# Cross-attention and mixture of experts: no priming block, x loaded first, the query stack on two queues, two maxima for each score tile

**Profile.** One profiled execution on the slowest core, in us unless ns is written; L12 is line 12 of the kernel. 1 busy time (PEld: TensorE's weight loads), 2 busy tenths in 40 slices (PEclk: granted clock), 3 DMA queues, 4 the chain that ended last, 5 costly groups with the idle time before them and its releaser, 6 DMA issues.

```text
span 789.7 us, 12181 instructions
## 1 busy us (share of the span) xinstructions
PE 698.5 (88%) x4160; PEld 576.8 (73%) x4160; DVE 451.9 (57%) x1135; ACT 348.7 (44%) x668; POOL 376.0 (48%) x363
## 2 busy tenths in 40 slices
PE   4768799999999987608999999999999999999993
PEld 2334455565555644408999999999999999999993
DVE  3675388878888666462554735536446464364431
ACT  2125153544535434024555545455454545554551
POOL 1530113413143135054475775766757667666643
PEclk8779899999999998657999999999999999999997
DMA  5679837766784736114151251522403425122222
GB/s 189 165 148 233 220 61 177 199 153 139 170 236 82 176 72 222 43 42 152 26 158 24 45 144 22 155 32 33 147 20 80 116 29 159 41 33 45 39 32 25
DMA packets 57330, 84.58 MB, mean 107 GB/s; under 512 B 20825, under 2 KB 45331, under 8 KB 54973
## 3 DMA queue, kind: packets, MB, share of 16 engines
q1 hardware_dynamic: 42053, 65.67, 30.5%
q0 software_dynamic: 14784, 17.47, 13.3%
q10 hardware_dynamic: 432, 0.66, 0.2%
HBM read 41.82 MB, written 20.68 MB: 79 GB/s over the span
## 4 chain that ended last, share of the span: by engine, by line
PE 35%; POOL 11%; issue 6%; DVE 2%; ACT 0%; DMA 0%; POOLq 0%; DVEq 0%; ACTq 0%
PE bank L1084 18%; PE bank L1068 15%; POOL out L1236 5%; POOL xin L1211 4%; POOL b2g L1227 2%; DVE ys L1170 1%; PE bank L1052 1%; DVE hl L1180 0%; DMA xin<-rows,near 0%; ACT hh L1126 0%; POOL near L1203 0%; ACT hf L1126 0%; DVE xl L1157 0%; POOLq L1236 0%; ACT xh L1114 0%
## 5 line engine op out<-in xcount | busy, mean ns | idle before, releaser
L1180 DVE TENSOR_TENSOR hl<-hf,hh 128x360 fp32r<-128x360 f32 x192 | 114.5, 602 | 194.8 <-ACT hf L1126 194.8
L1236 POOL DMA_INDIRECT out<-ys,near x72 | 131.9, 1832 | 131.4 <-DVE ys L1170 108.1
L1126 ACT ACTIVATE hh<-bank,b1s 128x360 fp32r<-128x360 f32 x192 | 107.8, 561 | 195.5 <-issue 100.2
L1084 PE MATMUL bank<-w2h,hh 128*120 128x256 f32 x576 | 162.4, 282 | 3.9 <-DVE ys L1170 3.4
L1084 PE MATMUL bank<-w2l,hh 128*120 128x256 f32 x576 | 162.0, 281 | 0.0
L1084 PE MATMUL bank<-w2h,hl 128*120 128x256 f32 x576 | 161.9, 281 | 0.0
L1211 POOL DMA_INDIRECT xin<-rows,near x72 | 97.1, 1349 | 27.5 <-issue 19.5
L1084 PEld LDWEIGHTS bank<-w2h,hh 128*120 128x120 f32 x576 | 104.6, 182 | 6.4 <-issue 5.3
L683 ACT ACTIVATE pr<-bank 102x512 f32<-102x512 f32 (+1 forms) x96 | 55.8, 592 | 117.4 <-PE bank L520 117.0
L1126 ACT ACTIVATE hf<-bank,b1s 128x360 f32<-128x360 f32 x192 | 106.2, 553 | 0.0
L1084 PEld LDWEIGHTS bank<-w2l,hh 128*120 128x120 f32 x576 | 104.7, 182 | 0.0
(11 more groups left out here) (125 smaller groups left out, 988.8 us busy)
## 6 DMA issues: line engine op xcount, KB each, us to landing
qs<-qh SPq DMA_DIRECT2D x96, 128.0 KB, 2.5
w1raw<-w SPq DMA_DIRECT2D x8, 1024.0 KB, 4.8
w2raw<-w SPq DMA_DIRECT2D x8, 1024.0 KB, 8.4
qs<-ql SPq DMA_DIRECT2D x48, 128.0 KB, 2.5
rows<-row SPq DMA_DIRECT2D x8, 528.0 KB, 3.4
xt<-x SPq DMA_DIRECT2D x8, 512.0 KB, 6.2
xr<-x SPq DMA_DIRECT2D x8, 512.0 KB, 5.2
out<-x SPq DMA_DIRECT2D x8, 512.0 KB, 3.1
```

The costliest lines, as they stand in the source:

```text
L1084: mm = pe.matmul(YB[t][0:TT, 0:D], h_[:, m % NH, TT * t:TT * t + TT], w_[eo][:, m, :], start=first, stop=final)
L1126: act.activation(h_[:, m % NH, 0:n], HB[at % 3][:, 0:n], ACT.Gelu_apprx_tanh, bias=b1s[:, e, m:m + 1]).then_inc(s[ready], 1)
L1180: dve.tensor_tensor(hl[:, m % NH, 0:n], hf[:, m % NH, 0:n], hh[:, m % NH, 0:n], ALU.subtract)\
L1236: pool.indirect_dma_start(out[:, :], bass.IndirectOffsetOnAxis(ap=near[eo][:, 3 * c + t:3 * c + t + 1].bitcast(U32), axis=0), ys[0:TT, y0, ...
```

**Starting point.**

- time, median of 3 runs: 792.0 us (790.82 to 792.05)
- profiled execution: its time, its span: 791.45 us, 789.7 us
- TensorE busy, 0 to 16 us: 4.68 us
- TensorE busy, 28 to 48 us; granted clock: 10.34 us; 0.57
- TensorE busy, 60 to 80 us; 80 to 100 us: 17.22 us; 14.43 us
- TensorE busy, 100 to 120 us; 120 to 160 us: 19.47 us; 38.41 us
- TensorE busy, 160 to 340 us; granted clock: 156.26 us; 0.92
- TensorE busy, 340 to 360 us: 2.64 us
- TensorE busy, 360 to 789 us; granted clock: 413.41 us; 0.99
- TensorE idle before L546, waiting for kbm<-k_diag, in 56 to 130 us: 5.5 us, once

**Reference program.**

```python
x = x + xattn(layernorm(x), ctx, ctx, ...)   # x: 4 x 1024 x 256, ctx: 4 x 77 x 256, 16 heads of 16
x = x + ffn(layernorm(x), Wg, W1, b1, W2, b2)
...
scores = jnp.einsum('bhld,bhsd->bhls', q, k) * SCALE
weights = jax.nn.softmax(scores, axis=-1)
...
probs = jax.nn.softmax(xf @ Wg, axis=-1)     # 8 experts
topv, topi = jax.lax.top_k(probs, 2)         # capacity of an expert: 1076 of 4096 tokens
h = jax.nn.gelu(jnp.einsum('ecd,edh->ech', expert_in, W1) + b1[:, None, :])
y = jnp.einsum('ech,ehd->ecd', h, W2) + b2[:, None, :]
```

**Change tried.** The priming block goes: waits compare with the plain count, and the loads and memsets of that block stand at the head of the attention block. There x is loaded right behind the context, before the other weights and the constants. In the step before the first scores, ScalarE issues nine of the 18 copies of the query stack and SyncE the other nine; in all other steps SyncE issues all 18. As a score tile holds keys of two heads only, it gets two one-hot rows and two rows of maxima instead of 16: VectorE writes `nm` by four operations, each of 6 columns in each of the four sub-tiles, instead of one operation of 16 columns, and SyncE copies 2 partitions of 12 rows by two issues, instead of 16 partitions by one issue that repeats each row twelve times.

```diff
-KROWS = 3 * 2 * HD + H
+KROWS = 3 * 2 * HD + 2
...
-            c[96 + GH * g + hl, C_OH + TW * t + p0:C_OH + TW * t + p0 + n] = 1
+            c[96 + hl - j, C_OH + TW * t + p0:C_OH + TW * t + p0 + n] = 1
...
-def after(count, primed=1):
+def after(count, primed=0):
...
-    nm = sb("nm", [P, SUB, H], F32)
-    nmt = sb("nmt", [H, CH], F32R)
+    nm = sb("nm", [P, SUB, 2 * NT], F32)
+    nmt = sb("nmt", [2 * NT, CH], F32R)
...
-    with ExitStack() as start:
-        block = start.enter_context(nc.Block())
-        counts = [*s.values(), *q_stacked, *whole["e"].values(), whole["s_w"], *row_stored]
...
-            sp.dma_start(cx, ctxT).then_inc(cs["ctx"], 16)
-            sp.dma_start(cc[:, 0:P], cst[:, 0:P]).then_inc(cs["ident"], 16)
...
-            prime(act, counts[4::5])
...
-            prime(pe, counts[0::5] + counts[1::5])
...
-            prime(dve, counts[2::5] + counts[3::5])
...
-    QS = 16 * 19
+    QS = 16 * 20
...
+        def sync_first(sp):
+            sp.dma_start(cx, ctxT).then_inc(cs["ctx"], 16)
+            sp.dma_start(xt[:], xv[0]).then_inc(s["x_loaded"], 16)
+
+        def act_first(act):
+            act.dma_start(wkv, watt[:, 0:2]).then_inc(cs["wk"], 16)
+            act.dma_start(bc[:], bcols).then_inc(cs["wk"], 16)
+            act.dma_start(cc[:, 0:P], cst[:, 0:P]).then_inc(cs["ident"], 16)
+            act.dma_start(bv_row[:], brows[0:1, :].to_broadcast([P, D])).then_inc(cs["wk"], 16)
...
-            if ln_on:
+            if ln_on and a_on:
                 sp.wait_ge(s["xn_ready"], after(SUB * (a + 1)))
                 sp.dma_start(xt[:], xv[a + 1]).then_inc(s["x_loaded"], 16)
...
-                for m in range(2):
-                    for t in range(3):
-                        p0, at = 64 * m + HD * t, 2 * (3 * m + t)
-                        for r, src in ((0, qh), (32, qh), (64, ql)):
-                            sp.dma_start(qs[r:r + 32, v, at:at + 2, :].bitcast(F32),
-                                         src[p0:p0 + 32].bitcast(F32)).then_inc(q_stacked[v], 16)
+                for m in range(2 if b_on else 1):
+                    stack_queries(sp, m, v)
...
-                sp.dma_start(qs[96:112, v, :, :].bitcast(F32),
-                             bcast(nmt[:].bitcast(F32).rearrange("h (a c) -> h a c", a=1), [H, NT, CH]))\
-                  .then_inc(q_stacked[v], 16)
+                for r in range(2):
+                    sp.dma_start(qs[96 + r:97 + r, v, :, :].bitcast(F32),
+                                 nmt[NT * r:NT * r + NT, :].bitcast(F32)).then_inc(q_stacked[v], 16)
...
+                    if not b_on:
+
+                        act.wait_ge(s["q_hi"], after(2 * (a + 1)))
+                        act.wait_ge(s["q_lo"], after(2 * (a + 1)))
+                        stack_queries(act, 1, v)
...
-                dve.tensor_scalar(nm[:], mx[:], -1.0, None, ALU.mult).then_inc(s["negmax"], 1)
+                for r in range(2):
+                    for side in range(2):
+                        dve.tensor_scalar(nm[:, :, NT * r + side:NT * r + NT:2].rearrange("p i (g j) -> p i g j", j=3),
+                                          mx[:, :, 8 * side:8 * side + 8].rearrange("p i (g h) -> p i g h", h=GH)
+                                          [:, :, :, r:r + 3], -1.0, None, ALU.mult).then_inc(s["negmax"], 1)
```

More of the change, by code:

```diff
@@ L127 @@
     table near_ready b2g_ready y_ready""".split()
-def prime(eng, semaphores):
-    for one in semaphores:
-        eng.sem_inc(one, 1)
-def after(count, primed=1):
-    return (max(count, 0) if isinstance(count, int) else count) + primed
+def after(count, primed=0):
+    return max(count, 0) + primed
 def build(nc, x, ctxT, watt, wg, bcols, brows, w1, b1, w2, b2, cst, out):
@@ L254, in attention_and_routing @@
     cs = {n: sem("c_" + n) for n in c_names}
-    with ExitStack() as start:
-        block = start.enter_context(nc.Block())
-        counts = [*s.values(), *q_stacked, *whole["e"].values(), whole["s_w"], *row_stored]
-        @block.sync
-        def _(sp):
-            sp.dma_start(cx, ctxT).then_inc(cs["ctx"], 16)
-            sp.dma_start(cc[:, 0:P], cst[:, 0:P]).then_inc(cs["ident"], 16)
[L266 to L270, removed]
-            prime(act, counts[4::5])
[L274 to L278, removed]
-            prime(pe, counts[0::5] + counts[1::5])
-        @block.vector
-        def _(dve):
-            prime(dve, counts[2::5] + counts[3::5])
[L284 to L292, removed]
     xr = sb("xr", [P, SUB, D], F32)
@@ L350, in values, with dve_first, pool_first @@
                               src[:, :, HD * hl:HD * hl + HD]).then_inc(loaded, 16)
+        def sync_first(sp):
[6 more added lines that the diff above has]
+            act.dma_start(bv_row[:], brows[0:1, :].to_broadcast([P, D])).then_inc(cs["wk"], 16)
+            act.wait_ge(cs["fill"], 1)
+            act.activation(ex[:], half[:], ACT.Exp).then_inc(cs["tables"], 1)
+        def dve_first(dve):
+            dve.memset(hi_hot[:], 0.0).then_inc(cs["tables_clear"], 1)
+            dve.memset(table[:], 0.0).then_inc(cs["base_set"], 1)
+            for a in range(2):
+                dve.memset(base[:, a:a + 1], float(CH // 2 * (a - 2))).then_inc(cs["base_set"], 1)
+        def pool_first(pool):
+            pool.memset(half[:], -0.5).then_inc(cs["fill"], 1)
+            pool.memset(lo_hot[:], 0.0).then_inc(cs["tables_clear"], 1)
         def sync_context(sp):
@@ L379, in act_context @@
             act.wait_ge(cs["cst"], 16)
-            act.activation(kst[96:112, :, :], cc[96:112, C_OH:C_OH + NT * TW].rearrange("p (t w) -> p t w", t=NT),
+            act.activation(kst[96:98, :, :], cc[96:98, C_OH:C_OH + NT * TW].rearrange("p (t w) -> p t w", t=NT),
                            ACT.Copy).then_inc(cs["hot"], 1)
@@ L488, in sync_step, with stack_queries @@
                 sp.dma_start(rv[j], row[:, v]).then_inc(row_stored[v], 16)
+        def stack_queries(eng, m, v):
+            for t in range(3):
+                p0, at = 64 * m + HD * t, 2 * (3 * m + t)
+                for r, src in ((0, qh), (32, qh), (64, ql)):
+                    eng.dma_start(qs[r:r + 32, v, at:at + 2, :].bitcast(F32),
+                                  src[p0:p0 + 32].bitcast(F32)).then_inc(q_stacked[v], 16)
         def stationary(sp, c, n, half):
@@ L503, in _ @@
         def _(sp):
+            sync_first(sp)
             steps(sp, sync_step)
@@ L620, in pe_step @@
                 if a_on and t == T_NEGMAX:
-                    pe.wait_ge(s["negmax"], after(a + 1))
+                    pe.wait_ge(s["negmax"], after(4 * (a + 1)))
                     for i in range(SUB):
-                        mm = pe.transpose(banks[2][0:H, P * i:P * i + P], nm[:, i, :], ident)
+                        mm = pe.transpose(banks[2][0:2 * NT, P * i:P * i + P],
+                                          nm[:, i, :], ident)
                     mm.then_inc(s["nmt_psum"], 1)
@@ L701, in act_step @@
                     act.wait_ge(s["nmt_psum"], after(a + 1))
-                    act.activation(nmt[:], banks[2][0:H, :], ACT.Copy).then_inc(s["nmt_ready"], 1)
+                    act.activation(nmt[:], banks[2][0:2 * NT, :], ACT.Copy).then_inc(s["nmt_ready"], 1)
                 if f_on and t == T_EX:
@@ L718, in _ @@
         def _(act):
+            act_first(act)
             steps(act, act_step)
@@ L762, in dve_step @@
             if a_on:
-                dve.wait_ge(s["negmax"], after(a))
+                dve.wait_ge(s["negmax"], after(4 * a))
                 maxima(dve, a, 0)
@@ L939, in _ @@
         def _(dve):
+            dve_first(dve)
             steps(dve, dve_step)
@@ L983, in _ @@
         def _(pool):
+            pool_first(pool)
             steps(pool, pool_step)
```

**Outcome.** The kernel now needs 0.51% less time.

The kernel after took 788.26 us (median of 9 runs, 787.25 to 790.32), the kernel before in the same comparison 792.17 us (9 runs). The ratio is 0.9949, with a 95% interval of 0.9933 to 0.9966: faster by 3.9 us, where 8.5 had been forecast, and outside the forecast range of 779 to 788.

A forecast was written before the change was run, and what follows sets the result against it. The prediction took the start to be bound by a chain of loads and small operations, and TensorE to be nearly always busy from about 100 us. Terms of 6.5 plus 2 gave 8.5 us, so 783.5 us, range 779 to 788.

The forecast's parts named there:

- The first term: From the start to the next query split, which TensorE needs for its maxima: gains about 6 to 6.7 us, summed as 6.5.
- the 2: Next chunk's copy of maxima: removes up to 2.7 us, part perhaps taken back by the key block wait; summed as 2.
- x was to land 4.2 us earlier: Kernel start: x issued near 1.2 us, landing near 6.7 instead of 10.93, about 4.2 us for everything behind it.
- its way to a slower end: Start and each chunk: constants hold up x and weights, extra VectorE operations delay maxima by 0.4 us; 794 us, slower 0.04.
- The small copy of the maxima was to go out without a wait for the queue and to land fast: First scores: queue wait goes, nearly 6 us of landing become 2.5; scores could start near 38 instead of 47.92.
- VectorE's work on the key tiles was to move by 4 us and the next query split by 6 to 6.7: Before the next query split: VectorE's context work leaves 2.33 us of slack, moves by about 4 only, less 0.4.
- The second chunk's copy of maxima was to give up to 2.7 us: Second chunk: up to 2.7 us more removed; the 5.5 us wait for the key block may take part back.
- The smaller copy and the additional VectorE operations were to cancel in later chunks: Later chunks: the smaller copy's gain and the cost of the extra VectorE operations roughly cancel.
- What the front gains was to reach the end: Whole kernel: TensorE is nearly always busy from about 100 us on, so gains at the front should reach the end.

The follow-up runs named there:

- the old front: The kernel after with priming block and late load of x as before, split stack and two maxima kept; 789.61 us, ratio 0.9959 to the kernel before.

**Why the prediction was wrong.**

The main cause of the measured gain: TensorE stops once, where the third chunk's keys are needed, for a 616 KB key block whose load stands far back on SyncE's queue, behind the copies of queries and maxima and the stores of keys. The change had that load issued 5.27 us earlier and landed 4.38 us earlier (89.52 to 85.14 us), and after it both kernels need the same 700 us. With that load moved ahead of twelve stores in the kernel after, the wait fell from 7.0 to 0.3 us and the kernel took 781.0 us instead of 788.3. The predicted gain was 8.5 us, 6.5 up to the maxima of the second chunk and 2 behind them. The first term is the one that failed: those maxima came 2.65 us earlier (52.70 against 55.35). Between them and the landing of the key block another 1.73 were gained, close to the 2. Step by step:

- **x was to land 4.2 us earlier, and everything behind it to move by that: wrong, and the main miss.** x landed 1.95 us earlier (8.98), since its load took 7.8 us, not the 5.5 that were given it. And x was not what the front waits for any more. TensorE's key projection waits for all loads that raise one semaphore, and the last, a row of value biases that it doesn't use, landed at 13.12 us (6.1 before). The projection stands ahead of the transposes of x on TensorE, so the first maxima came only 0.9 us earlier and SyncE's first copy of keys 0.05. The loss that the prediction named as its way to a slower end, large constants issued right behind x that hold up the start, may be what held x and that row; no run moved the constants. With that row taken out of the wait, the projection started at 7.84, the first maxima came another 3.8 us earlier, the key block landed 3.6 us earlier and the kernel took 785.1 us: 3.2 us less in the medians, 1.9 by the ratios (the intervals overlap), so part of what was forecast was there to be had. With the old front and the rest of the change, the kernel took 789.6 us, not clearly apart from 788.3.
- **The small copy of the maxima was to go out without a wait for the queue and to land fast, so that the first scores start near 38: the mechanism right, the start off by 5 us.** The copy went out 0.2 us after the maxima were there (37.76, then 37.95) and TensorE no longer waited for it. But the scores started at 43.12 (47.92 before), since the transposes of the next chunk, ahead of them on TensorE, waited for its normalization until 41.53.
- **VectorE's work on the key tiles was to move by 4 us and the next query split by 6 to 6.7: the limit was right, its size not.** That work ended 0.7 us later (50.87 instead of 50.18). VectorE was free for the normalization ahead of it only 0.8 us earlier, as the first maxima came only 0.9 earlier, and then waited 1.40 us for x of the second chunk. The split of the stack, which the prediction counted as a gain only, made that load slower: it took 7.4 us instead of 4.1, and over all kernels measured 6.1 to 8.1 with the split and 4.1 to 4.3 without. The maxima of the second chunk gained 2.65 us.
- **The second chunk's copy of maxima was to give up to 2.7 us and the wait for the key block to take part of it back: right in kind.** The wait for the copy was gone. TensorE came to the key block 5.9 us earlier (78.12 against 84.05, the ends of the waits less their lengths), and that wait grew from 5.5 to 7.0 us and took 1.5 back.
- **What it didn't see: the copy's size on SyncE's own queue.** Behind the copy of 16 partitions the next two stores took 3.75 us of SyncE's time, behind the two small ones 0.98. From the second copy to the key block's load, twelve more stores included, that is 13.69 us against 10.83, more than half of the 5.27 us by which that load was issued earlier.
- **The smaller copy and the additional VectorE operations were to cancel in later chunks: fits.** The four operations took 0.42 us where the one took 0.19, and the rest of the span did not change; no run separates the two.
- **What the front gains was to reach the end, as TensorE is nearly always busy from about 100 us on: it did.** The page before is less plain than that, with 2.64 us of work from 340 to 360, but 700.2 and 700.4 us follow the key block in the two kernels.

What the parts are worth, as ratios to the kernel before: the split of the stack alone 0.9970 (0.9954 to 0.9987), the two maxima alone 0.9986 (0.9971 to 1.0002), both 0.9959 (0.9944 to 0.9973), all but the split 1.000 (0.9984 to 1.0016). The two parts add up within the noise, and without the split no gain stands clear of it. The Trainium skill, page "Perfetto Trace Analysis", section "DMA Optimizations", says that when the issuing engine is the limit, sharing DMAs among the engines that can issue them may help. Here that holds: with nine of 18 issues moved to ScalarE, and nothing else changed, the first copy of maxima went out 3.8 us earlier (38.13 instead of 41.95). The page "DMA: Bandwidth & Descriptors" of the Trainium skill, section "Rules for kernel authors", adds that spreading saves issue time only, as all queues feed the same DMA engines. The traces agree on that side too: the load of the second chunk's x on SyncE, with ScalarE's nine copies under way, was the slower one (7.4 us instead of 4.1).

Three things stay open. The split alone took 2.8 us off the median while its profile shows the key block landing no earlier (90.10); that execution, at 790.73 us, was above the median of 789.5, and of the gain 0.9 us are seen in it, all behind the key block. What the early x is worth lies within the intervals: by the ratios, adding it gave 0.8 us beside the split and the two maxima (0.9959 to 0.9949), and cost 1.1 beside the two maxima alone (0.9986 to 1.000). And why the bias row lands so late was not taken apart: a 64 KB load was put ahead of it on ScalarE's queue, and 2.6 MB were issued on SyncE's at the same time.

**What to carry to other kernels.**

Before a load is moved forward, list every load that the next engine counts on, with the order of work on that engine: a semaphore shared by three loads lands with the slowest, and a small row that nobody needs yet can hold the first matmul. Where one queue issues for most of a stage, follow that queue to the place where the bottleneck engine waits for it, and count the gain there, not at the first thing that comes earlier. Issues moved to a second queue bring their traffic along: look which load meets it there (the second chunk's x, 4.1 to 7.4 us). A wait that grows by a part of what was gained upstream (5.5 to 7.0 us) names the next change: the load behind it wants a better place in the queue.

**What the runs showed of the hardware that was not expected.**

- A load of 128 KB that repeats one row in all partitions took 4.4 us to land behind the weights in the kernel before, and 10.8 us in the kernel after with the same bytes, other traffic being issued at the same time; the first load of x took 3.7 and 7.8, the second 4.1 and 7.4.
- What an issue costs its engine depended on the DMA issued ahead of it on the same queue: two stores of 616 KB each kept SyncE for 3.75 and 3.77 us behind the copy to 16 partitions (384 KB, in the two kernels that have it), and for 0.98 to 1.02 us behind two copies to one partition each (24 KB each, in the six others). Whether size, partitions or the repeated source does it is not separated.
- In the ten microseconds behind the key block the granted clock was 0.68 to 0.80 in the seven kernels whose TensorE had stood 5.5 to 8.5 us for it, and 1.00 in the one where it had stood 0.3 us (a load moved ahead of twelve stores). There the rest of the span was 697.4 us, against 698.7 to 702.3, which suggests that the wait costs more than its length.
- The same 97 matmuls took 22.24 us of TensorE in a stretch of 28 us of the kernel after, and 24.66 in the stretch of 30 us that answers to it in the kernel with the old front, at granted clocks of 0.88 and 0.84 (means over the stretch, so mixtures of the two levels, 2.4 and 1.2 GHz). The stretch is 2 us longer, as much as the differences that some of these runs were to tell apart:

```profile
282.00:310.00 28.00, 22.24 (x97) 13.33 (x97) 16.44 (x64) 10.92 (x20) 10.35 (x16) 0.88 0.42 122
```

```profile
283.00:313.00 30.00, 24.66 (x97) 14.39 (x97) 16.18 (x64) 11.03 (x20) 10.05 (x16) 0.84 0.38 112
```

The first line is of the kernel after, the second of the one with the old front (start and end of the stretch, its length, busy us of TensorE, its weight loads, VectorE, ScalarE and GpSimd, then granted clock, DMA share and GB/s).
